# Phase 1 side work cut into one unit of 256 to 384 tokens per double step, and issued ahead of P.V

**Trace summary.** The page is one execution under the profiler, slowest core; times in us unless marked ns, Lnnn a source line. Parts: engine busy times, 40 slices in busy tenths (PEclk is TensorE's granted clock), DMA queues, the critical chain, the costliest instruction groups (busy, mean ns, idle before and its releaser), DMA issues.

```text
span 1331.5 us, 32450 instructions; the slowest of 8 cores (1313.5 to 1331.5 us)
## 1 busy us (share of the span) xinstructions
PE 1152.2 (87%) x12960; PEld 472.7 (35%) x12960; DVE 554.5 (42%) x945; ACT 1117.7 (84%) x1190; POOL 90.6 (7%) x98
## 2 busy tenths in 40 slices
PE   1667999999999999999999999957799878977764
PEld 0454345335335335434434434411133222222221
DVE  6593332332333333333333333203446575565645
ACT  1345999999999999999999999979978997897923
POOL 3232000000100100100100000200000001001000
PEclk9988999999999999999999999999899999998986
DMA  9754001400500500500500000290001226215111
GB/s 245 159 156 86 4 11 37 70 10 11 97 10 10 97 10 7 93 10 11 97 10 10 11 9 11 59 181 9 10 9 65 72 104 167 65 48 167 48 34 63
DMA packets 72883, 79.45 MB, mean 60 GB/s; under 512 B 55840, under 2 KB 55968, under 8 KB 69664
## 3 DMA queue, kind: packets, MB, share of 16 engines
q0 software_dynamic: 36000, 49.30, 16.3%
q1 hardware_dynamic: 36448, 27.99, 8.6%
q10 hardware_dynamic: 288, 0.10, 0.0%
HBM read 64.91 MB, written 21.36 MB: 65 GB/s over the span
## 4 chain that ended last, share of the span: by engine, by line
PE 73%; DMA 9%; ACT 8%; issue 6%; DVE 4%; DVEq 0%; POOL 0%; SPq 0%; ACTq 0%; POOLq 0%
PE banks_ps L1141 18%; PE banks_ps L1157 16%; PE banks_ps L1018 13%; PE banks_ps L1031 9%; PE banks_ps L1127 8%; ACT PT_sb L961 8%; PE banks_ps L1168 3%; DMA wq_sb<-wqkv 3%; DMA zb_sb<-rd 2%; DMA rd<-zr_sb 1%; DMA zc_sb<-zd 1%; PE banks_ps L1087 1%; DMA xhq_sb<-x 1%; PE banks_ps L1065 1%; DMA zd<-zacc_sb 1%
## 5 line engine op out<-in xcount | busy, mean ns | idle before, releaser
L961 ACT ACTIVATE PT_sb<-banks_ps,negB_sb 128x1024 bf16<-128x1024 f32 x1024 | 1046.1, 1130 | 84.0 <-PE banks_ps L1143 83.0
L1157 PE MATMUL banks_ps<-PT_sb,v_sb 128*64 128x512 bf16 x1024 | 320.7, 395 | 10.1 <-DVE pvs_sb L659 8.9
L1159 PE MATMUL banks_ps<-PT_sb,v_sb 128*64 128x512 bf16 x1024 | 320.8, 395 | 0.0
L1141 PE MATMUL banks_ps<-qT_sb,kT_sb 64*128 64x512 bf16 x768 | 232.7, 383 | 31.5 <-ACT PT_sb L961 30.1
L1143 PE MATMUL banks_ps<-qT_sb,kT_sb 64*128 64x512 bf16 x768 | 233.6, 384 | 0.0
L1018 PE MATMUL banks_ps<-xhq_sb,wq_sb 128*64 128x512 bf16 x1536 | 196.9, 387 | 35.1 <-DVE xhq_sb L540 18.5
L1157 PEld LDWEIGHTS banks_ps<-PT_sb,v_sb 128*64 128x64 bf16 x1024 | 70.7, 108 | 230.5 <-issue 230.5
L1127 PE MATMUL banks_ps<-PT_sb,onesb_sb 128*32 128x512 bf16 x2048 | 136.7, 388 | 5.0 <-DVE xhq_sb L791 3.4
L1031 PEld LDWEIGHTS banks_ps<-wq_sb,xhq_sb 128*64 128x64 bf16 x4096 | 125.3, 111 | 29.8 <-issue 21.8
L1018 PEld LDWEIGHTS banks_ps<-xhq_sb,wq_sb 128*64 128x64 bf16 x1536 | 92.1, 111 | 122.5 <-issue 73.4
L1031 PE MATMUL banks_ps<-wq_sb,xhq_sb 128*64 128x128 bf16 x4096 | 134.7, 221 | 0.2 <-issue 0.2
(11 more groups left out here) (109 smaller groups left out, 773.3 us busy)
## 6 DMA issues: line engine op xcount, KB each, us to landing
PT_sb<-x SPq DMA_DIRECT2D x32, 512.0 KB, 7.3
zb_sb<-rd SPq DMA_DIRECT2D x64, 128.0 KB, 3.9
xhq_sb<-x POOLq DMA_DIRECT2D x16, 512.0 KB, 12.0
wq_sb<-wqkv POOLq DMA_DIRECT2D x24, 256.0 KB, 13.3
kv<-kT_sb POOLq DMA_DIRECT2D x6, 1024.0 KB, 4.7
kv<-v_sb POOLq DMA_DIRECT2D x6, 1024.0 KB, 10.1
kT_sb<-kv POOLq DMA_DIRECT2D x6, 1024.0 KB, 7.2
v_sb<-kv POOLq DMA_DIRECT2D x6, 1024.0 KB, 9.2
```

The source lines that it names most:

```text
L961: s.activation(out=PT_sb[:, (i % 16) * 1024:(i % 16) * 1024 + 1024], in_=score_ps[:, (i % 3) * 1024:(i % 3) * 1024 + 1024], func=AF.Exp, b ...
L1141: t.matmul(score_ps[:, o:o + 512], kT_sb[0:64, k0:k0 + 128], q[0:64, :], start=True, stop=True)
L1157: t.matmul(pv_ps[0:64, :], v_sb[:, vc:vc + 64], PT_sb[:, pt:pt + 512], start=a, stop=b, skip_group_check=True)
L1159: ins = t.matmul(pv_ps[64:128, :], v_sb[:, vc + 64:vc + 128], PT_sb[:, pt + 512:pt + 1024], start=a, stop=b, skip_group_check=True)
```

**Old kernel.**

- time, median of 3 (lowest to highest): 1331.37 us (1330.77 to 1331.74)
- profiled execution: its own time, its span: 1333.04 us, 1331.5 us
- spans of the 8 cores: 1313.5 to 1331.5 us
- TensorE matmuls (PE) busy: 1152.2 us, 87%
- ScalarE (ACT) busy: 1117.7 us, 84%
- VectorE (DVE) busy: 554.5 us, 42%
- exp, 1024 of 128x1024: 1046.1 us, mean 1130 ns
- ScalarE idle before exp for TensorE, 150 to 850 us: 35.7 us, 47 times

**Reference program.**

```python
h = layernorm(x) * ln_gamma + ln_beta                    # x: (4, 4096, 1024)
q, k, v = split(h @ w_qkv + b_qkv)                       # 16 heads of 64
attn = softmax(q @ k.T / 8) @ v
x = layernorm(x + x + attn @ w_out + b_out)
s = x @ Win + bin
g = (relu(s[..., None] * W1 + b1) * W2).sum(-1) + b2     # 64 small networks of 16
out = layernorm(x + g @ Wout + bout)
```

**Modification.** The 512-token units of phase 1 become units of 320 or 256 tokens (Q and K) and 384 or 256 tokens (V), one to a slot: 7 for Q, 13 for K, 12 for V and 4 bound steps fill the 36 slots of a pass. In every double step the side slot now stands between scores and `weigh`. Three of the four bound steps of a pass take their sums of squares with 4 matmuls of 512 columns in place of 16 of 1 column, and VectorE's maximum reads 512 columns in place of 16. VectorE copies the finished P.V bank out after reading the sums instead of before. Phase 2 keeps its list of units.

```diff
+CUTS = {"Q": [(320 * i, 320) for i in range(4)] + [(1280 + 256 * i, 256) for i in range(3)],
+        "K": [(320 * i, 320) for i in range(12)] + [(3840, 256)],
+        "V": [(1024 * i + o, w) for i in range(4) for o, w in ((0, 384), (384, 384), (768, 256))]}
...
+    q, k, v, b = ([(kind, n) for n in range(w)] for kind, w in (("Q", 7), ("K", 13), ("V", 12), ("B", 4)))
+    order = q + k[:2] + b[:1] + k[2:9] + b[1:2] + k[9:] + v[:2] + b[2:3] + v[2:4] + b[3:] + v[4:]
+    return {4 * (i // 3) + 1 + i % 3: u for i, u in enumerate(order)}
...
-                                v.tensor_reduce(nm_sb[:, ci:ci + 1], misc_ps[:, 0:16],
+                                v.tensor_reduce(nm_sb[:, ci:ci + 1], misc_ps,
...
                     for D in range(TOTAL):
-                        if D and D % RUN == 0:
-                            pv_out(D // RUN - 1)
                         u = unit_at(D)
                         if u and u[0] == "Z":
                             read_sums(u[1])
+                            if D % RUN == 0:
+                                pv_out(D // RUN - 1)
...
-                    def k_or_q(ps, p, r, n, kcs):
+                    def k_or_q(ps, p, r, x0):
-                        for kc in kcs:
+                        for kc in range(8):
                             for h in range(2):
                                 ins = t.matmul(ps[64 * h:64 * h + 64, :],
                                                wq(p, r, kc, 64 * h, 64 * h + 64),
-                                               xhT(kc, n * 512, n * 512 + 512),
+                                               xhT(kc, x0, x0 + ps.shape[-1]),
                                                start=kc == 0, stop=kc == 7,
                                                skip_group_check=True)
...
+                            for g in range(4):
+                                ins = t.matmul(misc_ps[32 * g:32 * g + 32, :], onesb_sb[:, 0:32],
+                                               sq_sb[:, g * 512:g * 512 + 512],
+                                               start=True, stop=True, skip_group_check=True)
...
                             scores(2 * D + 2)
                             scores(2 * D + 3)
-                        if D >= 1:
-                            weigh(2 * D - 2)
-                            weigh(2 * D - 1)
                         u = unit_at(D)
                         if u and u[0] == "Z":
                             sums(u[1])
...
                             tail_unit(u)
+                        if D >= 1:
+                            weigh(2 * D - 2)
+                            weigh(2 * D - 1)
```

More of the change, by code:

```diff
@@ L138, in unit_at @@
     if D % 4 == 0:
-        return ("Z", D // 4 - 1, 0, 1) if D else None
+        return ("Z", D // 4 - 1) if D else None
     if D >= PHASE2:
@@ L153, in count_misc @@
             m[u] = len(m)
-        elif u and u[2] == u[3] - 1:
+        elif u:
             m[("Z", 0, u[1]) if u[0] == "Z" else (u[0], D // DSTEPS + 1, u[1])] = len(m)
@@ L164 @@
 MISC = count_misc()
-D_MAX = [d for d in range(DSTEPS) if UNITS[d + (d % 4 == 0)] == ("B", 3, 0, 1) and d % 4][0]
+D_MAX = [d for d in UNITS if UNITS[d] == ("B", 3)][0]
 def build_nc():
@@ L341, in w_cols, with q_part @@
                     "(kc p) c -> p kc c", p=128)
+            def q_part(p, x0, w):
+                if x0 >= 1536:
+                    return q_of(p, 3)[:, x0 - 1536:x0 - 1536 + w]
+                return qT_sb[:, (p % 2) * 1536 + x0:(p % 2) * 1536 + x0 + w]
             def kv_buf(p):
@@ L435, in _ @@
                         else:
-                            g.wait_ge(t_m, MISC["V", p - 2, 7] + 1)
+                            g.wait_ge(t_m, MISC["V", p - 2, 11] + 1)
                         weights(p)
                         if p - 1 < 6:
-                            g.wait_ge(v_m, MISC["V", p - 1, 7] + 1)
+                            g.wait_ge(v_m, MISC["V", p - 1, 11] + 1)
                             spill(p - 1)
@@ L449, in residual @@
                                         ).then_inc(d_r[b], 16)
-                    g.wait_ge(t_m, MISC["V", 7, 7] + 1)
+                    g.wait_ge(t_m, MISC["V", 7, len(CUTS["V"]) - 1] + 1)
                     g.dma_start(out=bffo_sb, in_=bffo[None, :]).then_inc(d_bf, 16)
@@ L566, in squares @@
                         if ci == 0:
-                            v.wait_ge(v_m, MISC["Q", p, 3] + 1)
+                            v.wait_ge(v_m, MISC["Q", p, 6] + 1)
                             qs = qT_sb[:, qb:qb + 1536]
@@ L571, in squares @@
                         else:
-                            v.wait_ge(v_m, MISC["K", p, 4 * ci - 1] + 1)
+                            v.wait_ge(v_m, MISC["K", p, 6 * ci] + 1)
                             v.wait_ge(t_m, MISC["B", p, ci - 1] + 1)
@@ L614, in read_unit @@
                     def read_unit(p, u):
-                        kind, n, part, parts = u
-                        if part < parts - 1:
-                            return
+                        kind, n = u
                         if kind == "B":
@@ L621, in read_unit @@
                             return
-                        kb = kv_buf(p)
+                        x0, w = CUTS[kind][n]
+                        o, ps = kv_buf(p) + x0, misc_ps[:, 0:w]
                         v.wait_ge(t_m, MISC[kind, p, n] + 1)
@@ L626, in read_unit @@
                         if kind == "V":
-                            v.tensor_copy(v_sb[:, kb + n * 512:kb + n * 512 + 512],
-                                          misc_ps).then_inc(v_m)
+                            v.tensor_copy(v_sb[:, o:o + w], ps).then_inc(v_m)
                         elif kind == "K":
[L630 to L634, removed]
-                        else:
-                            v.tensor_scalar(q_of(p, n), misc_ps, bqkvT_sb[:, p:p + 1], None,
-                                            op0=ALU.add, op1=ALU.bypass).then_inc(v_m)
-                            if n == 3:
+                            v.tensor_scalar(kT_sb[:, o:o + w], ps, bqkvT_sb[:, 8 + p:9 + p],
+                                            None, op0=ALU.add, op1=ALU.bypass).then_inc(v_m)
+                            if n in (6, 12):
+                                squares(p, n // 6)
+                        else:
+                            v.tensor_scalar(q_part(p, x0, w), ps, bqkvT_sb[:, p:p + 1],
+                                            None, op0=ALU.add, op1=ALU.bypass).then_inc(v_m)
+                            if n == 6:
                                 squares(p, 0)
@@ L691, in split_bias @@
                         if k == 0:
-                            v.wait_ge(t_m, MISC["V", 7, 7] + 1)
+                            v.wait_ge(t_m, MISC["V", 7, len(CUTS["V"]) - 1] + 1)
                             v.memset(wfo_sb[64:128, :], 0.0)
@@ L1023, in k_or_q, with values @@
                         return ins
-                    def values(ps, p, n, blks):
-                        for blk in blks:
-                            o = n * 512 + blk * 128
+                    def values(ps, p, x0):
+                        for blk in range(ps.shape[-1] // 128):
+                            o = x0 + blk * 128
                             for kc in range(8):
@@ L1047, in group @@
                         if r == 1:
-                            values(bank0[g % 2], 0, n, range(4)).then_inc(t_g0)
+                            values(bank0[g % 2], 0, n * 512).then_inc(t_g0)
                         else:
-                            k_or_q(bank0[g % 2], 0, r, n, range(8)).then_inc(t_g0)
+                            k_or_q(bank0[g % 2], 0, r, n * 512).then_inc(t_g0)
                     def transposes(n):
@@ L1082, in bound @@
                             t.wait_ge(v_m, m)
[L1083 to L1086, removed]
+                        if ci < 3 and p:
+                            t.wait_ge(v_sq, 3 * p + ci + 3)
+                            for g in range(4):
+                                ins = t.matmul(misc_ps[32 * g:32 * g + 32, :], onesb_sb[:, 0:32],
+                                               sq_sb[:, g * 512:g * 512 + 512],
+                                               start=True, stop=True, skip_group_check=True)
+                        elif ci < 3:
+                            t.wait_ge(v_sq, 5)
+                            for c in range(48):
                                 ins = t.matmul(misc_ps[:, c:c + 1],
-                                               sq[:, c * 128:c * 128 + 128],
+                                               sq0_sb[:, c * 128:c * 128 + 128],
                                                onesb_sb[:, 0:1], start=True, stop=True,
@@ L1104, in unit @@
                             return
[L1105 to L1109, removed]
+                        x0, w = CUTS[kind][n]
+                        t.wait_ge(v_m, MISC[kind, p, n])
+                        if kind == "Q" and n == 0:
```

(9 more changed lines are left out.)

**Outcome.** Change in run time: -0.6%.

| | before | after |
|---|---|---|
| median (lowest to highest) of 4 runs, us | 1331.07 (1327.61 to 1331.74) | 1321.72 (1320.52 to 1323.17) |
| profiled execution: its own time, its span, us | 1333.04, 1331.5 | 1323.17, 1321.5 |
| spans of the 8 cores, us | 1313.5 to 1331.5 | 1312.8 to 1321.5 |
| phase 1 with side units, mean of 8 cores, us | 738.3 | 730.2 |
| the rest up to the end, mean of 8 cores, us | 469.2 | 469.8 |

The ratio of after to before is 0.994, with a 95% interval of 0.9924 to 0.9957: faster. The phase 1 row is taken from GpSimd's timeline, from the first store of K and V of pair 0 to the load of the output bias. Phase 1 became 8.1 us shorter, and the rest up to the end did not (469.2 and 469.8 us).

A forecast was written before the change was run, and what follows sets the result against it. TensorE, not exp, was taken to bound phase 1. Per pass 1.3 + 0.7 - 0.5 - 0.2 = 1.3 to 1.5 us, over 7 passes 9 to 10 us off: 1322 us, range 1310 to 1333.

The forecast's parts named there:

- The bound: Phase 1: TensorE, not exp, sets the pace; in 100 us TensorE has a 0.66 us gap, ScalarE idles 5.7 us.
- even steps by themselves: Phase 1 whole-unit double steps: cutting evenly gives nothing by itself, since TensorE must stream the same columns.
- The waits: Phase 1, first half of a unit after P.V: about 16 waits of 0.08 us a pass removed, 1.3 us.
- The price of more matmuls: Phase 1, 20 Q and K units instead of 12: 64 more matmul pairs cost 0.5 us a pass.
- the 8 ns: Estimated fixed cost of each added matmul pair of the Q and K units.
- The bound steps: Phase 1: each drops from 0.54 to about 0.3 us on TensorE; three in a pass give 0.7 us.
- waits on exp: Short bound steps of phase 1: TensorE waits about 0.2 us each; 0.2 us subtracted per pass.
- The other side: Around every phase 1 unit: shape gaps of 0.08 us on both sides cost 18 us, giving 1339 us; slower 0.17.

**Why the prediction was right.**

The main cause: TensorE is the bound of phase 1, and the change takes away its waits for VectorE's read of the one PSUM bank that all side work shares. A pass is 48 double steps, each with one side slot. The steps with units of the projections Q, K and V took 72.22 us in a pass and take 70.25; all other steps together became 0.70 us longer, which leaves 1.27 us a pass, 8.9 us in 7 passes; phase 1 became 8.1 us shorter. A run of the changed kernel that reads each unit out in four pieces shows the cause directly: with the read lengthened from 0.55 to 0.92 us and TensorE's work and order kept, a pass went from 102.93 to 109.28 us and the kernel to 1363.5 us.

- **The bound.** The prediction said that TensorE and not exp bounds phase 1, and that even steps by themselves give nothing. Both hold as far as the runs go. With the 512-token units kept and only the side slot moved ahead of P.V, steps of 2.8 us remain, and 0.54 us a pass is gained; with the even cuts and a slow read, everything is lost. Cutting alone did gain half, but through the shorter read.
- **The waits.** The prediction counted about 16 waits of 0.08 us in a pass, put down to the read of a unit, worth 1.3 us, and charged 0.5 us against them for 64 more matmul pairs. Measured, the unit steps became 1.97 us shorter, against a net forecast of 0.8. It had overlooked the waits for the read of the row sums: in the kernel before, a unit behind sums starts 0.32 us after P.V where 0.22 us is the pace, and with 0.69 us the read of the sums is nearly as long as that of a unit. Counted in TensorE's timeline of the second pass, core 0, 12 units waited behind sums (11 of them 0.10 us, one 0.21), and only 5 waited 0.08 us behind a Q or K unit (3 more 0.02 us behind a V unit): about 1.8 us in all, most of it not of the kind foreseen, of which about 0.2 us is left after the change. What else made up the 1.97 us is open.
- **The two halves** of the change cure different waits. The order, with the side slot between scores and P.V, puts the wait behind sums into the gap of 0.08 us that TensorE has wherever the operand shape changes, and which has to be paid in either place; this alone gave 1326.51 us, with the row sums behind a half unit now waiting instead. The cuts shorten the read of a unit to 0.55 us; this alone gave 1326.88 us, with the wait behind the sums left. Together they gave 1321.72 us, and in phase 1 the two halves nearly add up: 4.5 and 3.4 us alone, 8.1 us together.
- **The price of more matmuls** was mis-sized: 8 pairs of 256 columns make a step of 1.96 us where 4 pairs of 512 made one of 1.95 us, so 4 more pairs cost about 0.01 us, not 4 times 8 ns. At that rate (2.6 ns a pair before rounding) 64 more pairs cost about 0.16 us a pass and not 0.5. No run shows the 8 ns.
- **The bound steps** were the step of the argument that failed. Four matmuls of 512 columns in place of 16 of one column were to give 0.7 us a pass, less 0.2 us for waits on exp. With the old 16 matmuls put back, the pass stayed at 102.93 us. From start to start the wide form saves 0.14 us, not 0.24, and none of it counts: the step is as short as exp lets it be, 1.75 us, in either form. The four bound steps in fact became 0.15 us longer, because one of them now waits 0.39 us for the copy of the P.V bank that comes after the read of the sums. The sum had a slip here too: it names 0.2 us of waiting for each bound step and takes it off once; for three it would be 0.6 us, and the total 0.9 us a pass, about 6 us.
- **A cost not foreseen.** TensorE now waits 0.51 us for exp once in a pass, when ScalarE has the three small operations of the bound between two exps. That is the step of 2.64 us that makes the 12 steps with sums longer (25.37 against 24.82 us).
- **The other side.** The fear that a gap opens on both sides of every unit did not come true: P.V follows a unit of the same shape without one. From a 320-column unit's start to the next matmuls are 1.11 us when P.V follows, and 1.21 us in the run with the old order, when scores follow; the step of such a unit, where nothing waits, is 2.18 us in either order.

So the mechanism, shorter waits for VectorE's read, was right, while the total of 9 to 10 us came out in part by luck: the waits gave more, the extra matmuls cost less, the bound steps gave nothing, and the waits for exp cost more. Two things stay open. The move of VectorE's P.V copy was never run apart from the order. And in the fifth pass of the changed kernel TensorE stalls for 0.5 to 1.4 us in the middle of one unit, on six of the eight cores, with no releaser in the trace; that pass gained 0.2 us on the mean of the cores instead of 1.3, some 0.7 us of it lost to this stall, and the shortfall covers the difference between 8.9 and 8.1 us.

**What to carry to other kernels.**

Where one PSUM bank goes back and forth between two engines, lay out the round trip: the read has to end before the producer comes back, and both its length and the work placed in between can be changed. A wait costs nothing when it falls into a gap that has to be paid anyway, such as a change of operand shape, so put the instruction that waits behind the shape change and not behind work of its own shape. And before shortening a step, look at who sets its end: a step that already ends with the other engine gives nothing back.

**What the runs showed of the hardware.**

- Where TensorE waits for the bank, it starts 0.15 us after VectorE's read ends, for reads of 0.69, 0.75 and 0.92 us alike. In the changed kernel the read of 320 columns leaves room: it ends at 355.77 + 0.55 = 356.32, and the row sums start 0.23 us later, at 356.55, when the shape change allows it. Most are like this one; in the other read shown, at 353.66, 0.17 us is left. It is the read of the row sums that stands at the edge: it ends at 349.40 + 0.69 = 350.09, and the unit starts 0.15 us later, 0.32 us behind the last scores where the shape change takes 0.31.
- VectorE's read out of PSUM with a bias takes 0.48 us for 256 columns, 0.55 for 320 and 0.75 for 512, so about 0.2 us of it is fixed (an estimate from the three); four pieces of 80 columns took 0.92 us. The addition of 512 columns of sums took 692 ns. The Trainium skill, page "VectorE: DVE Perf Modes", section "The TRN2 errata", gives (N+151)/0.96 ns for an fp32 addition of two tensors, 691 ns at N = 512. The trace agrees, here with one operand in PSUM, while that section is about operands in SBUF.
- The change of operand shape costs TensorE about 0.08 us (0.31 us between starts instead of 0.23), at a granted clock of 1.00 in this stretch, the upper of the two levels, 2.4 GHz.
